# Attention scores from stacks of 50 rows in the array's two halves, head by head, with exponentials of one head beside maxima of a later one

**Profiler page.** How to read it: one execution, slowest core, us unless ns; L and a number is a source line. 1 busy time by engine, 2 the same in 40 slices (tenths; PEclk the granted TensorE clock), 3 DMA queues, 4 the chain that set the end, 5 groups by cost and what they waited for, 6 DMA issues and landing times.

```text
span 237.1 us, 4118 instructions; the slowest of 8 cores (222.2 to 237.1 us)
## 1 busy us (share of the span) xinstructions
PE 211.2 (89%) x1684; PEld 154.8 (65%) x1684; DVE 121.4 (51%) x244; ACT 96.0 (41%) x164; POOL 58.1 (25%) x64
## 2 busy tenths in 40 slices
PE   4579970799999999999999999997996899999994
PEld 4467950567656675567655765565672799999992
DVE  3597784114364595134862258537337374555412
ACT  3686232006300172134723264476445653434111
POOL 6359100000000001020205202055900016575510
PEclk9999996555555555555555555897999999999999
DMA  6991021000450400044000500081160035100002
GB/s 139 294 321 54 4 44 30 15 3 11 79 177 0 138 0 0 4 140 174 0 0 4 178 3 1 3 286 73 61 252 0 3 90 115 33 0 3 0 0 88
DMA packets 8002, 16.71 MB, mean 70 GB/s; under 512 B 2128, under 2 KB 2384, under 8 KB 7984
## 3 DMA queue, kind: packets, MB, share of 16 engines
q1 hardware_dynamic: 7984, 16.46, 23.3%
HBM read 14.81 MB, written 0.52 MB: 65 GB/s over the span
## 4 chain that ended last, share of the span: by engine, by line
PE 76%; DVE 11%; ACT 5%; issue 3%; DMA 2%; SPq 1%; DVEq 0%; ACTq 0%
PE banks L1140 13%; PE banks L1046 9%; PE banks L996 8%; PE banks L1024 8%; PE banks L997 8%; PE banks L1152 6%; PE banks L1025 5%; PE banks L920 5%; PE banks L1065 3%; PE banks L957 3%; DMA x_in<-in_x_keys 2%; PE banks L999 2%; PE banks L1053 2%; DVE stats L683 1%; DVE x_in L724 1%
## 5 line engine op out<-in xcount | busy, mean ns | idle before, releaser
L759 DVE TENSOR_REDUCE maxima<-banks 128x1 f32<-128x512 f32 (+3 forms) x96 | 49.2, 552 | 59.9 <-PE banks L999 49.0
L550 ACT ACTIVATE probs<-banks 128x1024 f32<-128x1024 f32 (+3 forms) x44 | 37.5, 874 | 51.4 <-PE banks L1028 46.3
L996 PE MATMUL banks<-k_twice,q_both 32*128 32x512 f32 (+3 forms) x96 | 44.2, 678 | 9.4 <-issue 9.2
L997 PE MATMUL banks<-k_rest,q_neg 32*128 32x512 f32 (+3 forms) x96 | 37.0, 535 | 0.0
L1024 PE MATMUL banks<-q_both,k_twice 32*128 32x512 f32 (+3 forms) x96 | 30.7, 594 | 1.8 <-ACT probs L550 1.8
L996 PEld LDWEIGHTS banks<-k_twice,q_both 32*128 32x128 f32 x96 | 20.1, 298 | 17.9 <-issue 11.2
L440 POOL TENSOR_TENSOR wo_lo<-wo_raw,wo_hi 128x512 fp32r<-128x512 f32 x4 | 5.1, 1274 | 83.1 <-ACT wo_hi L589 83.1
L1140 PE MATMUL banks<-xn_hi,up_hi 128*128 128x256 f32 (+1 forms) x88 | 24.9, 283 | 0.4 <-DVE xn_lo L893 0.4
L1046 PE MATMUL banks<-probs,v_all 128*32 128x256 f32 (+7 forms) x384 | 24.8, 405 | 0.0
L1140 PE MATMUL banks<-xn_lo,up_hi 128*128 128x256 f32 (+1 forms) x88 | 24.8, 282 | 0.0
L1140 PE MATMUL banks<-xn_hi,up_lo 128*128 128x256 f32 (+1 forms) x88 | 24.8, 282 | 0.0
(11 more groups left out here) (131 smaller groups left out, 369.7 us busy)
## 6 DMA issues: line engine op xcount, KB each, us to landing
up_raw<-in_wgu_t SPq DMA_DIRECT2D x10, 512.0 KB, 3.9
wd_raw<-in_wd_t SPq DMA_DIRECT2D x10, 256.0 KB, 4.1
x_in<-in_x_keys SPq DMA_DIRECT2D x8, 256.0 KB, 7.0
wo_raw<-in_wo_t SPq DMA_DIRECT2D x4, 256.0 KB, 2.8
w_raw<-in_wqkv_t SPq DMA_DIRECT2D x1, 768.0 KB, 10.7
w_raw<-in_wqkv_t SPq DMA_DIRECT2D x1, 512.0 KB, 8.9
cos<-in_cos_t SPq DMA_DIRECT2D x1, 512.0 KB, 11.5
sin<-in_sin_t SPq DMA_DIRECT2D x1, 512.0 KB, 12.4
```

What stands on the lines that cost most here:

```text
L550: act.activation(probs[:, (NS * p + j) % PRING, :, at:at + cols], exp_banks[i % ERING][:, :, 0:cols], ACT.Exp, scale=SCALE).then_inc(ring_ ...
L759: done = dve.tensor_reduce(maxima[:, p % 2, col:col + 1], bank[:, at:at + k1 - k0], X, ALU.max)
L996: pe.matmul(to, q_both[rows, odd, queries], k_twice[rows, odd, k0:k1], start=True, stop=False)
L997: mm = pe.matmul(to, q_neg[rows, odd, queries], k_rest[rows, odd, k0:k1], start=False, stop=not diagonal)
```

**Timings so far.**

| | us |
|---|---|
| median of 3 runs | 239.48 (239.12 to 239.98) |
| the profiled execution's own time | 238.63 |
| its span on the slowest core | 237.1 (cores: 222.2 to 237.1) |
| TensorE busy | 211.2 (89%) |
| VectorE busy | 121.4 (51%) |
| ScalarE busy | 96.0 (41%) |
| GpSimd busy | 58.1 (25%) |
| share of TensorE in the chain that ended last | 76% |

**Reference program.**

```python
x = x + attn(layernorm(x), Wq, Wk, Wv, Wo)
x = x + ffn(layernorm(x), w_gate, w_up, w_down)
# attn, for each of the 32 query heads, with key head n = head // 4
q, k = rope(h @ Wq.T), rope(h @ Wk.T); v = h @ Wv.T
logits = where(causal, q @ k.T / 4, finfo.min)
out = softmax(logits) @ v          # all heads side by side, then out @ Wo.T
# ffn
y = (silu(h @ w_gate.T) * (h @ w_up.T)) @ w_down.T
```

**Patch.** Keys and queries of a head are packed into stacks of rows: high, high and low keys against high, low and high queries (48 rows), and two more rows for the negated maximum (50). Each stack lies in the upper or the lower 64 rows of the array, so one matmul makes a head's score block where two did. The heads go one at a time, with 9 steps of 512 columns each; the maxima of head n + 2 run beside the exponentials of head n, which lies in the other half. Masks come after both. A short tile of late keys shares a step with an early one. Two tiles of maxima of up to 1024 columns form their ring; exponentials have three banks and are read 512 at a time (before: two double banks, up to 1024 at a time). The stacks are packed by small copies, three for the keys and three for the queries of each head, in place of ScalarE operations. The sum in the rope goes from VectorE to GpSimd. All value projections stand before the first maxima; two turns of the identity fill each step of the stretch that has only maxima. The copies of a head's output come after every head.

```diff
-PAIRS = [(0, 2), (4, 6), (1, 3), (5, 7)]
-HEADS = [pair[lane] for pair in PAIRS for lane in range(LANES)]
-NP = len(PAIRS)
+NP = NKV // LANES
+HALF_OF = [0, 1, 1, 0, 0, 1, 1, 0]
+STACK_K, STACK_E = 3 * HD, 3 * HD + 2
...
-ERING = 2
-MRING = 3
+ERING = 3
+MRING = 2
...
-STEPS = [[(t, q0, min(CHUNK, COLS - q0)) for q0 in range(GCOLS * t, COLS, CHUNK)] for t in range(ST - 2)]
...
+E_UNITS = [[(0, 0, 512)], [(0, 512, 512)], [(1, 128, 512)], [(1, 640, 384), (7, 896, 128)], [(2, 256, 512)],
+           [(2, 768, 256), (6, 768, 256)], [(3, 384, 512)], [(3, 896, 128), (5, 640, 384)], [(4, 512, 512)]]
+STEPS = [[0], [1, 7], [2, 6], [3, 5], [4]]
+LAST_UNIT = [1, 3, 5, 7, 8]
+M_UNITS = [[(3, 0, 512)], [(7, 0, 512)], [(7, 512, 1024)], [(6, 0, 512)], [(6, 512, 896), (0, 0, 128)], [(5, 0, 512)],
+           [(5, 512, 768), (1, 0, 256)], [(4, 0, 512)], [(4, 512, 640), (2, 0, 384)]]
+M_READS = [[3], [7], [6, 0], [5, 1], [4, 2]]
+FILLED_AT = [0, 2, 4, 6, 8]
+NU, NS, ND = len(E_UNITS), len(STEPS), len(M_READS)
+TURN_AT = NU + 1
+LAG = NU + 8
+SLOTS = NKV * NU + LAG
+PV_LATER = [4, 3, 3, 3, 3]
...
+def exp_at(k):
+    n, u = divmod(k - LAG, NU)
+    return (n, u) if n >= 0 else (None, None)
+def turn_at(k):
+    n, u = divmod(k - TURN_AT, NU)
+    return n if u == 0 and 0 <= n < NKV else None
+RING = []
+for slot in range(SLOTS):
+    if exp_at(slot)[0] is not None:
+        RING.append(("exp", *exp_at(slot)))
+    if turn_at(slot) is not None:
+        RING.append(("turn", turn_at(slot), 0))
+RING_AT = {what: i for i, what in enumerate(RING)}
+def values_at(k):
+    return [(n, j) for n in range(NKV) for j in range(NS) if LAG + NU * n + LAST_UNIT[j] + PV_LATER[j] == k]
...
-        k_twice = sb("k_twice", [P, 2, SEQ], F32R)
-        k_rest = sb("k_rest", [P, 2, SEQ], F32R)
-        q_both = sb("q_both", [P, 2, COLS], F32R)
-        q_neg = sb("q_neg", [P, 2, COLS], F32R)
-        probs = sb("probs", [P, PRING, LANES, COLS])
+        k_stack = sb("k_stack", [P, NP, SEQ], F32R)
+        q_stack = sb("q_stack", [P, NP, COLS], F32R)
+        probs = sb("probs", [P, PRING, COLS])
...
+            def pack(n, part, to, src, done):
+                row = base_of(n) + part * HD
+                sp.dma_start(to[row:row + HD, n // 2, :].bitcast(F32), src[n * HD:(n + 1) * HD].bitcast(F32)).then_inc(done[n], 16)
+            def pack_k(n):
+                pack(n, 0, k_stack, k_hi, k_in)
+                pack(n, 1, k_stack, k_hi, k_in)
+                if n == 0:
+                    sp.wait_ge(lower_done, HALVES)
+                row = base_of(n) + 2 * HD
+                sp.dma_start(k_stack[row:row + HD, n // 2, :].bitcast(F32).rearrange("p (c k) -> p c k", c=HALVES),
+                             k_lo[n * HD:(n + 1) * HD, :, :].bitcast(F32)).then_inc(k_in[n], 16)
+            def pack_q(n):
+                pack(n, 0, q_stack, q_hi, q_in)
+                pack(n, 2, q_stack, q_hi, q_in)
+                if n == 0:
+                    sp.wait_ge(lower_done, len(ROPES))
+                pack(n, 1, q_stack, q_lo, q_in)
+            def store_neg(n):
                 for part, made in enumerate((neg_copied, neg_rest)):
-                    sp.wait_ge(made, p + 1)
-                    row = rows_of(n).start + (1 - odd) * HD + part
-                    sp.dma_start(q_neg[row:row + GROUP + 1:GROUP, odd, :].bitcast(F32).rearrange("m (g c) -> m g c", c=GCOLS),
-                                 neg_max[:, part, :].bitcast(F32)).then_inc(neg_in[p], 16)
+                    sp.wait_ge(made, n + 1)
+                    row = base_of(n) + STACK_K + part
+                    sp.dma_start(q_stack[row:row + 1, n // 2, :].bitcast(F32).rearrange("m (g c) -> m g c", c=GCOLS),
+                                 neg_max[:, part, :].bitcast(F32)).then_inc(neg_in[n], 16)
...
+            for n in range(3):
+                pack_k(n)
+            sp.wait_ge(upper_done, len(ROPES))
+            for n in range(3):
+                pack_q(n)
+            pack_k(3)
+            pack_q(3)
+            store_neg(0)
+            for n in (4, 5):
+                pack_k(n)
+                pack_q(n)
+            store_neg(1)
+            for n in (6, 7):
+                pack_k(n)
+                pack_q(n)
+            store_neg(2)
+            for n in range(NKV):
+                sp.wait_ge(k_in[n], 16 * 3)
+                sp.wait_ge(q_in[n], 16 * 3)
...
-            def in_rows(tile, odd, c):
-                return tile[:, odd, :].rearrange("p (g h r) -> p h g r", h=GH, r=GR)[:, 2 * c:2 * c + 2, :, :]
-            def upper(r, odd):
+            def upper(r):
                 kind, c = ROPES[r]
                 act.wait_ge(roped, r + 1)
+                if r == 0:
+                    act.wait_ge(w_lo_done, WB)
                 if kind == "k":
-                    act.activation(k_twice[:, odd, c * CHUNK:(c + 1) * CHUNK], by_cos[r], ACT.Copy).then_inc(upper_done[odd], 1)
+                    act.activation(k_hi[:, c * CHUNK:(c + 1) * CHUNK], by_cos[r], ACT.Copy).then_inc(upper_done, 1)
                 else:
-                    act.activation(in_rows(q_both, odd, c), by_cos[r].rearrange("p (h g r) -> p h g r", h=2, r=GR), ACT.Copy
...
+                    to = q_hi.rearrange("p (g h r) -> p h g r", h=GH, r=GR)[:, 2 * c:2 * c + 2, :, :]
+                    act.activation(to, by_cos[r].rearrange("p (h g r) -> p h g r", h=2, r=GR), ACT.Copy).then_inc(upper_done, 1)
...
-            def exp_unit(p, e):
...
+            def exp_unit(n, u):
+                i = RING_AT["exp", n, u]
+                step = NS * n + u // 2
+                if u % 2 == 0 and step >= PRING:
+                    act.wait_ge(pv_done, step - PRING + 1)
+                act.wait_ge(ring_filled, NU * n + u + 1)
+                at = u % 2 * CHUNK
+                act.activation(probs[:, step % PRING, at:at + CHUNK], ring_ps[i % ERING], ACT.Exp, scale=SCALE
+                               ).then_inc(ring_read, 1)
...
-                    invert_half(p - 1, e - 6)
-            join_max(LAST_PAIR)
-            rest_of_neg(LAST_PAIR)
+            rotate(0)
+            rotate(1)
+            lower(0)
+            rotate(2)
+            lower(1)
+            rotate(3)
+            lower(2)
+            lower(3)
+            for n in range(NKV):
+                for d in range(ND):
+                    max_read_of(n, d)
+                    if d == 1 and n >= 1:
+                        rest_of_neg(n - 1)
...
-            def max_scores(m):
...
+                        pe.wait_ge(neg_rest, n + 1)
+            def wait_exp(n, u):
+                room_for(RING_AT["exp", n, u])
+                if u == 0:
+                    pe.wait_ge(neg_in[n], 16 * 2)
+            def wait_max(n, u):
+                if u == 0:
+                    pe.wait_ge(k_in[n], 16 * 3)
+                    pe.wait_ge(q_in[n], 16 * 3)
+                if n == 0 and u == 0:
                     pe.wait_ge(rows_set, GH + 1)
                     pe.wait_ge(mask_set, 1)
-                for lane, n in enumerate(PAIRS[p]):
...
+                i = ND * n + (u + 1) // 2
+                if (u == 0 or u % 2 == 1) and i >= MRING:
+                    pe.wait_ge(max_read, i - MRING + 1)
+            def exp_scores(n, u):
+                i, at, pieces = RING_AT["exp", n, u], 0, []
+                rows = slice(base_of(n), base_of(n) + STACK_E)
+                for t, q0, cols in E_UNITS[u]:
+                    pieces.append((ring_ps[i % ERING][:, at:at + cols], t, q0, cols))
+                    at += cols
+                for to, t, q0, cols in pieces:
+                    mm = pe.matmul(to, k_stack[rows, n // 2, t * P:(t + 1) * P], q_stack[rows, n // 2, q0:q0 + cols],
+                                   start=True, stop=q0 != GCOLS * t, skip_group_check=True)
+                return mm, [(to[:, 0:GCOLS], later, own_rows) for to, t, q0, _ in pieces if q0 == GCOLS * t]
+            def max_scores(n, u):
+                i, at, masked = ND * n + (u + 1) // 2, CHUNK if u and u % 2 == 0 else 0, []
+                rows = slice(base_of(n), base_of(n) + STACK_K)
+                for g, k0, k1 in M_UNITS[u]:
+                    to = max_ps[i % MRING][:, at:at + k1 - k0]
+                    mm = pe.matmul(to, q_stack[rows, n // 2, g * GCOLS:(g + 1) * GCOLS], k_stack[rows, n // 2, k0:k1],
+                                   start=True, stop=k1 != P * (g + 1), skip_group_check=True)
+                    if k1 == P * (g + 1):
+                        masked.append((to[:, k1 - k0 - P:], own_rows, later))
+                    at += k1 - k0
+                return mm, masked
+            def mask(n, masked, mm):
+                rows = mask_rows(n)
+                for to, left, right in masked:
+                    mm = pe.matmul(to, left[rows, :], right[rows, :], start=False, stop=True, skip_group_check=True)
+                return mm
+            def turn_max(n):
+                i = RING_AT["turn", n, 0]
+                room_for(i)
```

(210 more changed lines are left out.)

325 lines of the change are left out of this document (75 added, 250 removed).

**Predicted.** The prediction took TensorE, mostly at its low 1.2 GHz clock, to bound the attention part; about 18 us from the score steps and about 10 us from the value projections gave 239.5 - 28 = about 212 us, range 199 to 227 us.

**Outcome.** New time over old: 1.0741, so slower.

| | before | after |
|---|---|---|
| median | 239.30 us | 257.08 us (256.5 to 257.17) |
| ratio | | 1.0741, 95% interval 1.0708 to 1.0774 |
| spans by core | 222.2 to 237.1 us | 250.5 to 255.3 us |
| mean granted clock by core | 0.747 to 0.831 | 0.684 to 0.712 |

The page of the kernel after (slowest core, 6): the span, the busy time, TensorE's busy tenths and granted clock in 40 slices of 6.4 us, and the chain that ended last.

The account below looks back on a forecast made before the run.

Parts of the forecast that it names:

- What sets the time: Attention part: TensorE sets its end, at 11.3 us a head against 6.2 for VectorE and 5.5 for ScalarE.
- The front: Before the exponentials: value projections leave the maxima-only stretch to fill the rope and packing-copy waits, about 10 us gained.
- The step of 512 + 512 columns: Attention scores: 0.8 us a step with masks, 22.7 us a pair instead of 28.5, about 18 us gained.
- The products with the values: Attention part, TensorE: unchanged by the change, at 8.3 us a pair of heads.
- The clock: Attention part: TensorE mostly at 1.2 GHz, with three pairs' worth of heads run at that low level.
- The way to a slower result: Two row groups overlap less, low clock lasts through projections: 1.4 us a step, about 245 us; slower given chance 0.08.

**Why the prediction was wrong.**

**What sets the time.** TensorE does, through the whole attention part, in both kernels. That part of the reading held: with one head at a time ScalarE's exponentials (0.60 us for 512 columns) and VectorE's maxima still spend 77 and 68 us waiting for it.

**The front: about 10 us earlier. Held in its number, only in part as it was argued.** The value projections were to fill the time of the rope and the wait for the packing copies. The first exponential scores came at 69.7 us in place of 80.2, but the wait for the copies stayed (3.81 us in the chain, 4.48 before), and the first maxima came no earlier (44.5 us, 43.2 before): only the stretch with maxima alone is shorter, 25.3 us in place of 36.9. The projections, 6.3 us of the chain there before, have left it. Part of the rest is work put off: the exponentials now start after 17 of 72 steps of maxima, before after 15 of 44.

**The step of 512 + 512 columns at 0.8 us, 22.7 us a pair, 18 us gained in all. This failed, and is the first part of the cause.** The prediction let the halved number of matmuls shorten what lies between them. It made nothing quicker: a pair of heads took 29.9 us against 28.5, both at 1.2 GHz. The estimate had no row behind it. The trace of the kernel before had one: eight 512-column matmuls and two masks in 1.30 us, because two rounds of four share one start and one set of masks. The changed kernel puts two matmuls behind each start, 0.94 us, or 1.88 us for the same scores; with the waits for turned maxima (0.6 to 1.1 us a head) and the steps made of several pieces, a step came to (14.9 - 4.6) / 9 = 1.14 us, where 4.6 us are a head's products with the values. The experiment that shows it changes no work: with the same steps issued in twos, four score matmuls and then the masks of both, the kernel took 241.4 us in place of 257.1, with the clock at the same low level until 164 us or later; 10.4 us of that were there by 126.5 us. Issuing every score matmul twice lengthened such a step by 0.44 us, from 0.72 to 1.16 up to its mask, so of the 0.72 some 0.3 are the start. Leaving out the masks, matmuls of only 128 columns, gave 232.4 us. The products with the values, taken as unchanged at 24.8 / 3 = 8.3 us a pair, were a smaller miss: by the chains they took 8.8 us before and 9.3 after.

The Trainium skill, "TensorEngine Tiling (Array Packing)", Key Properties, says that changing the tiling mode drains the TensorE. Before, masks and scores were both tiles of 32 rows; after, scores are tiles of 64 rows with masks of 32 between them. The traces fit this: a score matmul starts 0.09 us after the masks' start before (115.56 and 115.65 us) and 0.21 us after it in the changed kernel (104.17 and 104.38 us). No run changed the mask's tile size alone, so how much of the loss is this drain isn't separated from the mask's own streaming.

**The clock. The prediction took it as given, and this is the second part.** It priced three pairs at the low level and left the rest as it was. With the measured 29.9 us a pair its own sum would give 239.5 + 3 x 1.4 - 10 = 234 us; the other 23 us aren't in the steps as it counted them. Before, every core had the high level back for part of the exponentials, from between 93 and 150 us on; after, none had it before 184 to 193 us, in the output projection. What that is worth shows in the kernel before, in one window on two cores, 7 and 2 (busy us, with the number of instructions, of TensorE, its weight loads, VectorE, ScalarE and GpSimd; then the granted clock, the DMA share and GB/s):

```profile
93.00:121.00 28.00, 26.81 (x393) 17.56 (x389) 18.51 (x42) 15.05 (x23) 5.78 (x7) 0.98 0.24 79
```

```profile
93.00:121.00 28.00, 28.00 (x257) 17.51 (x255) 12.78 (x28) 11.51 (x18) 2.68 (x3) 0.50 0.20 67
```

393 matmuls against 257 in the same 28 us. The slowest core had the high level for about 29 of its last 33 us of attention. At 1.5 times the rate that is worth some 16 us, as an estimate from these two counts, and the slowest core after got 4 of them back in its own last 7 us: about 12 of the 27.8 us by which the part from the first exponentials on grew. Three pairs at 1.4 us are 4 more; the rest, with the maxima put off, isn't separated. Nor is it enough to hand the clock back: with TensorE kept busy ahead of the first maxima it fell within some 3 to 8 us of them (253.7 us), and after a dense burst in the fifth head it fell again 7 us after its rise on seven cores and 17 us after it on one (257.8 us). A head took 10.1 us while it lasted and 15.2 without.

**The way to a slower result.** The prediction gave it 8% and 245 us, through less overlap and a low clock in the output projections. The direction is what happened, but not at that price: it put a step at 1.4 us, and one took 1.14. What it left out is the high level among the exponentials, which the kernel before had and this one hasn't. The output projection did run at the low level for three of its four groups of matmuls on the slowest core (2.86, 2.86 and 2.77 us for six matmuls, against 2.68, 1.59 and 1.59 before), which is 2.6 us.

**Main cause.** The change cuts TensorE's work into steps too small for what each step costs besides streaming (0.94 us for what streams in 0.43), which takes the expected gain away (29.9 us a pair of heads where 22.7 were forecast), and with these steps the high clock neither comes back nor holds among the exponentials, which takes the loss on top (about 12 us by the estimate). Issued in twos, the same steps give back 15.7 of the 17.8 us. The first is shown by that run; how the steps keep the clock low is not.

**Open.** What exactly in a stretch of matmuls raises the clock isn't settled. Not the end of the idle time ahead (filled, and the level falls anyway), and not twice the streaming of 48 or 50 rows (299.7 us, the clock low throughout the attention part). Dense stretches of 128 rows raised it (the projections, the burst). In the kernel before, with four row groups in use, it rose on every core; with its pairs reordered so that the first seven steps of the first and the third pair kept to two row groups, it was low on every core in those and rose on every core between them (246.8 us). That points to the rows in use at once, of which the changed kernel keeps two stacks at a time, but no run varied them alone, and in the kernel before the first rise came anywhere from 93 to 150 us. The Trainium skill, "TensorE: Matmul & The Clock Gate", HAM oscillation, describes waits for transfers that drop the level again and again. After the burst a wait stood ahead of the fall here too, but TensorE was idle for no more than 1 us at a time, and with the idle time ahead of the maxima filled the level fell while TensorE was shown busy for 3.00 of 3 us. So by these runs no long wait is needed to lose it.

**What to carry to other kernels.**

Fewer matmuls isn't less time: count how many of them share one start and one change of tile shape, and price a step from a stretch of the trace where such a step stands alone (here 1.30 us for eight in the kernel before, 0.94 us for two in the changed one). Small matmuls of another shape between the large ones, such as 128-column masks, cost more than their columns (2.6 us a head for 16 here), so gather them behind several large ones. And when a tuned kernel runs half of a stage at the high clock, a change that thins TensorE's work out puts that at stake as well: write it down as a term of its own.

**What was unexpected in the hardware.**

- TensorE shown busy for 9.00 of 9 us kept the low level (0.50), with maxima and turns of the identity in it. Being shown busy in the profile isn't enough for the high clock.
- Stores of 4 KB behind weight loads in the same queue: a store of negated maxima took 6.17 us to land, and stood behind five issues on SyncE, in the kernel without masks, and 5.90 us behind the same issues with the steps issued in twos. The changed kernel's chain has no such store; the quicker ones run into the loads.
- The masks of 128 columns, 16 a head, were worth 2.6 us a head, about 0.16 us each, while their columns alone stream in 0.11 us (a quarter of the 0.43 us that 512 take) and partly side by side.
